# Softmax weights of the wavelet levels moved from the value weights to the reciprocals, and semaphores cleared at the end of every stage

### Which function is being tuned?

```python
glob = chunked_causal_linear_attention(q, k, v, chunk=chunk_size)
scale_w = jax.nn.softmax(haar_scale)
num_levels = haar_scale.shape[0]
for lvl in range(num_levels):
    block = 2 ** (lvl + 1)
    k_lvl = causal_block_mean(k, block) @ haar_Wk[lvl].T
    v_lvl = causal_block_mean(v, block) @ haar_Wv[lvl].T
    glob = glob + scale_w[lvl] * chunked_causal_linear_attention(q, k_lvl, v_lvl, chunk=chunk_size)
```

### Which lines change?

It has three parts. `Stage` now enters `cleanup_on_exit`, so that each stage, nested ones too, clears and frees the semaphores allocated in it and ends at one more barrier of all engines; the same around each sublayer is gone. In `global_inputs` the projections of two levels are copied from PSUM together, without the share `w`. In `linear_levels`, `invert` takes the maximum with a tensor_scalar, waits no longer for `scaled`, and for the groups of the four levels multiplies the reciprocals by the level's share.

```diff
@@ class Stage
     def __enter__(self):
+        self.stack.enter_context(self.nc.cleanup_on_exit())
         return self
@@ global_inputs
-                for level in range(LEVELS):
-                    at = 2 * (level % 2)
-                    dve.wait_ge(made, 2 * (level // 2) + 2)
-                    dve.tensor_copy(Wc[:, level + 1, 0:P], nps[level // 2][:, tile(at)])
-                    dve.tensor_scalar(Wc[:, level + 1, P:2 * P], nps[level // 2][:, tile(at + 1)], w[:, level:level + 1], None,
-                                      ALU.mult).then_inc(w_copied, 1)
+                for b in range(LEVELS // 2):
+                    dve.wait_ge(made, 2 * b + 2)
+                    dve.tensor_copy(Wc[:, 2 * b + 1:2 * b + 3, :].rearrange("p l x -> p (l x)"), nps[b][:]).then_inc(w_copied, 1)
@@ linear_levels
                 def invert(G):
                     dve.wait_ge(reduced, TPC * (G + 1))
-                    if G >= 2:
-                        dve.wait_ge(scaled, G - 1)
-                    den = sums[G % 2][:, :, VH:]
-                    dve.scalar_tensor_tensor(rec[G % 2][:], den, 1e-6, den, ALU.max, ALU.max).then_inc(den_done, 1)
-                    dve.wait_ge(den_done, G + 1)
-                    dve.reciprocal(rec[G % 2][:], rec[G % 2][:]).then_inc(rec_ready, 1)
+                    dve.tensor_scalar(rec[G % 2][:], sums[G % 2][:, :, VH:], 1e-6, None, ALU.max).then_inc(den_done, 1)
+                    dve.wait_ge(den_done, G + 1 + max(G - NC, 0))
+                    ins = dve.reciprocal(rec[G % 2][:], rec[G % 2][:])
+                    if G >= NC:
+                        ins.then_inc(den_done, 1)
+                        dve.wait_ge(den_done, G + 2 + G - NC)
+                        ins = dve.tensor_scalar(rec[G % 2][:], rec[G % 2][:], w[:, G // NC - 1:G // NC], None, ALU.mult)
+                    ins.then_inc(rec_ready, 1)
@@ build
-        with nc.cleanup_on_exit():
-            residual_and_norm(g, first=True)
+        residual_and_norm(g, first=True)
         for n, sublayer in enumerate(SUBLAYERS):
             g.last = n == len(SUBLAYERS) - 1
-            with nc.cleanup_on_exit():
-                sublayer(g)
+            sublayer(g)
```

More of the change, by code:

```diff
@@ L2070, in _, with linear_levels @@
                 ch.link(dve.tensor_scalar(w[:], w[:], s1[:, 0:1], None, ALU.mult))
-                for level in range(LEVELS):
-                    at = 2 * (level % 2)
-                    dve.wait_ge(made, 2 * (level // 2) + 2)
-                    dve.tensor_copy(Wc[:, level + 1, 0:P], nps[level // 2][:, tile(at)])
-                    dve.tensor_scalar(Wc[:, level + 1, P:2 * P], nps[level // 2][:, tile(at + 1)], w[:, level:level + 1], None,
-                                      ALU.mult).then_inc(w_copied, 1)
-def linear_levels(g, qp, qtok, ntok, Wc, tri, means, own_head, fixed_in, glob):
+                for b in range(LEVELS // 2):
+                    dve.wait_ge(made, 2 * b + 2)
+                    dve.tensor_copy(Wc[:, 2 * b + 1:2 * b + 3, :].rearrange("p l x -> p (l x)"), nps[b][:]).then_inc(w_copied, 1)
+def linear_levels(g, qp, qtok, ntok, Wc, w, tri, means, own_head, fixed_in, glob):
     nc, nT = g.nc, g.nT
@@ L2428, in hale_attention @@
             global_inputs(g, qp, qtok, ntok, Wc, w)
-            linear_levels(g, qp, qtok, ntok, Wc, tri, means, own_head, fixed_in, glob_tok)
+            linear_levels(g, qp, qtok, ntok, Wc, w, tri, means, own_head, fixed_in, glob_tok)
             glob, hidden, alpha = ntok, qp, qtok
```

### What does the profiler show before the change?

One profiled execution on the slowest core, in us unless ns is written; L12 is line 12 of the kernel. 1 busy time (PEld: TensorE's weight loads), 2 busy tenths in 40 slices (PEclk: granted clock), 3 DMA queues, 4 the chain that ended last, 5 costly groups with the idle time before them and its releaser, 6 DMA issues. The chain is left out here.

```text
span 5538.5 us, 65767 instructions
## 1 busy us (share of the span) xinstructions
PE 4611.0 (83%) x22489; PEld 1694.3 (31%) x22489; DVE 3324.7 (60%) x4839; ACT 2570.7 (46%) x4680; POOL 1013.6 (18%) x936
## 2 busy tenths in 40 slices
PE   6949999796049999957499998768988949999889
PEld 3422222342023333323122222345554412222244
DVE  5356555334975555334688885334984368888543
ACT  2325555333003344422288886234432318888733
POOL 0000000000006787820000000034970000000000
PEclk8979999897569999977699999778998969999989
DMA  1010000000000000000100000021000010000000
GB/s 58 19 62 32 29 29 23 13 19 0 0 7 3 3 5 3 5 28 1 52 28 24 24 30 5 6 78 29 1 1 16 15 53 28 26 24 28 6 19 19
DMA packets 43291, 118.18 MB, mean 21 GB/s; under 512 B 13768, under 2 KB 14792, under 8 KB 41960
## 3 DMA queue, kind: packets, MB, share of 16 engines
q1 hardware_dynamic: 40432, 113.17, 6.0%
q0 software_dynamic: 2560, 1.19, 0.1%
HBM read 89.61 MB, written 19.01 MB: 20 GB/s over the span
## 5 line engine op out<-in xcount | busy, mean ns | idle before, releaser
L856 DVE TENSOR_REDUCE 45_heads_mx<-45_heads_mps 128x1 f32<-128x1024 f32 x512 | 602.4, 1218 | 83.7 <-PE 45_heads_mps L735 82.4
L856 DVE TENSOR_REDUCE 72_heads_mx<-72_heads_mps 128x1 f32<-128x1024 f32 x512 | 602.3, 1218 | 83.7 <-PE 72_heads_mps L735 82.4
L830 ACT ACTIVATE 72_heads_p<-72_heads_sps 128x512 f32<-128x512 f32 x1024 | 552.8, 596 | 111.7 <-PE 72_heads_sps L756 108.1
L830 ACT ACTIVATE 45_heads_p<-45_heads_sps 128x512 f32<-128x512 f32 x1024 | 552.7, 596 | 111.8 <-PE 45_heads_sps L756 108.0
L856 DVE TENSOR_REDUCE 9_heads_mx<-9_heads_mps 128x1 f32<-128x1024 f32 (+7 forms) x384 | 332.7, 908 | 241.8 <-PE 9_heads_mps L738 235.9
L1686 ACT ACTIVATE 30_latent_heads_p<-30_latent_heads_ring 128x512 f32<-128x512 f32 x512 | 277.3, 594 | 386.0 <-PE 30_latent_heads_ring L1605 374.6
L1704 DVE TENSOR_REDUCE 30_latent_heads_mx<-30_latent_heads_ring 128x1 f32<-128x512 f32 x512 | 322.9, 684 | 198.2 <-PE 30_latent_heads_ring L1585 198.2
L830 ACT ACTIVATE 9_heads_p<-9_heads_sps 128x512 f32<-128x512 f32 (+3 forms) x640 | 313.9, 532 | 231.9 <-PE 9_heads_sps L759 125.2
L756 PE MATMUL 45_heads_sps<-45_heads_qs,45_heads_ks 123*128 123x512 bf16 x1024 | 311.2, 386 | 4.9 <-ACT 45_heads_p L830 4.9
L756 PE MATMUL 72_heads_sps<-72_heads_qs,72_heads_ks 123*128 123x512 bf16 x1024 | 310.8, 385 | 5.2 <-ACT 72_heads_p L830 5.2
L1561 POOL TENSOR_TENSOR 30_latent_heads_psum<-30_latent_heads_psum,30_latent_heads_p 128x1024 f32<-128x1024 f32 x112 | 263.6, 2353 | 87.6 <-ACT 30_latent_heads_p L1686 87.6
(11 more groups left out here) (907 smaller groups left out, 7368.8 us busy)
## 6 DMA issues: line engine op xcount, KB each, us to landing
56_local_heads_qs<-scratch_q_parts SPq DMA_DIRECT2D x48, 96.0 KB
56_local_heads_ks<-scratch_k_parts SPq DMA_DIRECT2D x48, 96.0 KB
4_experts_wbuf<-in_L0f_experts SPq DMA_DIRECT2D x8, 514.0 KB
12_experts_wbuf<-in_L0f_experts SPq DMA_DIRECT2D x8, 514.0 KB
66_experts_wbuf<-in_L3f_experts SPq DMA_DIRECT2D x8, 514.0 KB
75_experts_wbuf<-in_L3f_experts SPq DMA_DIRECT2D x8, 514.0 KB
9_heads_qs<-scratch_q_parts SPq DMA_DIRECT2D x32, 96.0 KB
9_heads_ks<-scratch_k_parts SPq DMA_DIRECT2D x32, 96.0 KB
```

What stands on the lines that cost most here:

```text
L830: act.activation(pslot[x % PS][:, 0:CW - off], sps[e % SB][:, 0:CW - off], ACT.Exp, scale=SCALE / 2).then_inc(ex_done, 1)
L856: dve.tensor_reduce(mx[h % 2][:, i, half:half + 1], mps[x % 2][:, 0:w], AX.X, ALU.max).then_inc(mx_taken, 1)
```

### What were the times without the change?

| | |
|---|---|
| median of three runs | 5550.31 us |
| the profiled execution | 5540.24 us, span 5538.5 us |
| mean granted clock of TensorE | 0.899 |
| busy, share of the span: PE, DVE, ACT, POOL | 83%, 60%, 46%, 18% |
| instructions | 65,767 |
| first multiplication by the queries in stage 59, `linear`, to its last invert | 3851.6 to 4132.6 us |

### What did the forecast say?

VectorE was taken to bound the linear-attention stage, and every stage's exit to lie on the path. Sum: 5550 + 22 (multiplication) + 30 (exits) - 1 (copies) = 5601 us; predicted 5600 us, range 5570 to 5625.

### Did it help?

Change in run time: +1.3%.

The changed kernel takes 5623.81 us (median of four executions, 5620.80 to 5624.61), against 5552.34 us for the kernel before beside it. The ratio is 1.0133 with a 95% interval of 1.0114 to 1.015: 1.3% slower. The profiled execution after spans 5624.6 us, the one before 5538.5 us; the latter was the fastest of its kernel and the former, at 5626.35 us, the slowest of its own, so the two traces lie 86 us apart where the medians lie 71 us apart.

What follows compares the result with a forecast made beforehand.

Steps and rivals of the forecast that it cites:

- both causes that the prediction named: Linear-attention stage: up to 22 us for the added tensor_scalar on VectorE; every stage's exit: 30 us for 60 more.
- That a tensor_scalar waits for GpSimd: Linear-attention stage: the maximum's new form waits like the old, mean 1374 ns, so no gain is expected on it.
- The strongest other side that the prediction named: Linear-attention stage: unwaiting tensor_scalars take about 0.17 us, VectorE loses 21 us; exits cost 21 us; about 5549 us.
- The term of the multiplication, 22 us,: Linear-attention stage, VectorE: the added tensor_scalar on the reciprocals costs up to 16 x 1.37 = 22 us.
- The exits: Every stage's end: 60 more clearings with barrier, each 0.35 to 0.89 us, taken as 60 x 0.5 = 30 us.
- The wider copies of the weights: Four narrow pairs of copies that become two wide ones give back about 1 us.

Runs made afterwards that it cites:

- the new arithmetic alone: Only the new invert and the new copies of the weights, semaphores cleared once a sublayer, against the kernel before: 5593.51 us, ratio 1.0092.

### Why the prediction missed: an idle TensorE lost its clock

The prediction was 5600 us with a range of 5570 to 5625. The time, 5623.81 us, lies at the upper edge of that range, and the change cost 71 us by the medians where about 50 were forecast. That the median is inside by 1.2 us is luck: the profiled execution took 5626.35 us, and the interval of the ratio reaches to 5636 us. The direction and both causes that the prediction named were right; one cost was left out of the sum and one was sized low.

**Main cause.** The new multiplication of the reciprocals by the share, 64 elements a partition and 16 times in the linear-attention stage, made that stage 48 us longer (297.75 to 345.56 us in the traces), and with the new arithmetic alone the kernel took 50 us more. About 25 us of it are the operation's duration, of which some 21 us are waiting for GpSimd (16 x 1558 ns, where the shortest took 254 ns); about 20 us are TensorE's clock, which fell because that wait left TensorE idle.

**That a tensor_scalar waits for GpSimd** was right. The prediction argued it from a tensor_scalar of four elements that took 169 ns as a rule and up to 828 ns beside a GpSimd addition. In the changed kernel the maximum averaged 1343 ns against 1374 ns in its old two-operand form, and the multiplication 1558 ns; 33 of their 36 executions ended within 0.06 us after a GpSimd instruction, and the three that ran while GpSimd stood idle took 195 to 255 ns. With the values in between held in PSUM, so that neither operation had both its sides in SBUF, they took 228 and 284 ns every time, and the stage fell to 285.68 us. The Trainium skill, in SBUF — State Buffer, section "Who interferes with whom", says that a tensor_scalar in a 2-port mode contends with GpSimd for a shared pair of ports, as an exclusive lock held for the whole instruction, that an operation with two inputs in SBUF contends with GpSimd's reads, and that one with at most one SBUF input outside the 2-port modes does not contend. By that rule the old form, with two inputs in SBUF, waits, and the new form waits if it runs in a 2-port mode; the traces agree, with 1374 and 1343 ns for the two forms and 228 ns with a side in PSUM, though no run shows the mode itself. The strongest other side that the prediction named, a tensor_scalar that does not wait on these strided operands, did not come about.

**The term of the multiplication, 22 us,** was close for what it described: 16 x 1558 ns = 24.9 us of VectorE's busy time. The step that failed is that the stage would grow by this alone because VectorE was its bound. The sum had no term for what the other engines do while VectorE waits. In the kernel before, TensorE waited 1.52 us in such a group and kept a granted clock of 1.00, as the stretch around that wait shows (the number after the five busy times is the clock):

```profile
3954.84 0.51 PE L2168 MATMUL 59_linear_kps<-59_linear_v,59_linear_ktok 128*128 128x144 f32 x2 [1.52 <-DVE 59_linear_terms L2250]
...
3955.19 1.88 PE L2147 MATMUL 59_linear_tps<-59_linear_prod,57_hale_global_fixed 128*128 128x512 f32 x4
```

```profile
3954.00:3959.00 5.00, 4.16 (x14) 2.34 (x15) 4.96 (x9) 2.05 (x6) 4.35 (x5) 1.00 0.01 3
```

With a third operation in the row it waited 3.32 us, and in the 5 us behind that wait the granted clock was 0.50, that is 1.2 GHz instead of 2.4:

```profile
3980.00:3987.00 7.00, 7.00 (x35) 4.93 (x35) 6.84 (x10) 4.08 (x10) 6.87 (x7) 1.00 0.00 1
...
3990.80:3995.80 5.00, 5.00 (x11) 2.92 (x12) 2.98 (x5) 0.00 (x0) 0.38 (x1) 0.50 0.00 0
```

(Two stretches of the trace after, ahead of the wait and behind it.) The prefix sums of the products took 3.62 us instead of 1.88, and VectorE, the bound till then, waited up to 2.02 us for those of the keys, which TensorE makes next: 23.8 us over the stage instead of 3.4. Seven useless matmuls a group, put into TensorE's list ahead of its wait, kept the clock up and shortened the stage from 345.56 to 325.49 us, with nothing changed on VectorE. The Trainium skill, in TensorE: Matmul & The Clock Gate, section "What's actually happening", says that the clock depends on how busy TensorE has lately been, with the throttled state as the default; this trace agrees, with a clock of 1.00 ahead of the wait and 0.50 behind it.

**The exits.** The prediction priced 60 added exits at 0.5 us, 30 us in all. With the clearing alone the kernel took 28 us more (5571.81 against 5543.65 us). This term was right. What it held to be the range, 0.35 to 0.89 us, came from idle times ahead of a stage that clear the semaphores of a whole sublayer. One small stage's exit showed 0.41 us: TensorE's idle time ahead of the next stage went from 1.03 to 1.44 us.

**The wider copies of the weights,** forecast to give back 1 us: stage 58, which holds them, went from 14.42 to 13.70 us with the whole change but to 14.59 us with the arithmetic alone, and took 14.61 us with the clearing alone and the copies as before, so nothing is shown of that term.

So the sum as it should have been is 25 us (the multiplication) + 20 us (the clock) + 28 us (the exits) = 73 us, against the 71 us measured. Some 3 us of the stage's 48 us belong to neither of the first two. Of these, 2 us are in VectorE's busy time outside the multiplication, and why they came is open. The 28 us of the clearing alone include 3 us in the same stage (300.72 us, at a granted clock of 0.95 instead of 0.96), so the terms are not quite separate.

### What carries over to other kernels?

A very small VectorE operation is not priced by its size when GpSimd is busy all the time: look in the trace for operations whose maximum is far above their minimum, and whose end coincides with the end of a GpSimd instruction; here a side in PSUM took them from 1.3 to 1.6 us down to 0.23 to 0.28 us. When time is added to the engine that bounds a stage, ask which engine waits for it and for how long without work, and compare the clock behind the longest such wait; here a wait that grew from 1.5 to 3.3 us cost almost as much again as the operation itself. And a barrier with clearing, 0.4 to 0.5 us, is nothing once but 28 us when sixty stages have it.

### What did the runs show of the hardware that was not expected?

- A pause of TensorE of 1.52 us in a group left the granted clock at 1.00, one of 3.32 us was followed by 0.50. So it went with all nine pauses of 1.51 to 1.53 us in the stage before and with all twelve of 3.02 to 4.45 us after. In between it went both ways: a pause of 2.65 us in the kernel before left 1.00, one of 2.64 us at the same place, with the clearing alone added, was followed by 0.50. Over the whole stage the clock went from 0.96 to 0.89, and with matmuls in the pauses to 0.97.
- More work made the stage faster: 112 useless matmuls of 256 columns shortened it by 20 us.
- The reciprocal of 64 elements, with both sides in SBUF, took 552 to 554 ns in every one of its 20 executions, while tensor_scalars of the same size just ahead of it and behind it ranged up to 2011 ns. None of the 20 waited for GpSimd.
